# Making a batch's q and k earlier in the round, in a memory area per batch, with fewer transfers of maxima

## The chip, the core and the metric

The kernel runs on one core of a Trainium2 chip. The core has five engines that work side by side and wait for each other through semaphores: PE multiplies matrices (PEld is its loading of weights), ACT applies functions, DVE and POOL work on vectors, SP here only starts transfers. PE writes its results into PSUM banks; sixteen DMA engines move data between memory and the on-chip buffers. The metric is the time of one execution in microseconds (us).

## The reference

A model of four parts, each added onto the stream `x` of 8 batches x 512 tokens x 256 features: attention a, a mixture of experts, attention b, the same mixture of experts again. In both attentions there are 16 heads of 16 features. What matters here:

```python
# attention a, of layernorm(x)
scores = einsum('bhid,bhjd->bhij', q, k) / 4 - distance * slope[h]
scores = where(causal, scores, -inf)
out = softmax(scores) @ v  @ o_w
# attention b, of layernorm(x): k and v are rebuilt from a latent of 64 features
latent_kv = (x @ W_k + x @ W_v) @ W_down_kv
k, v = latent_kv @ W_up_k, latent_kv @ W_up_v
scores = (q @ k.T) / 16 * exp(-0.01 * abs(t_i - t_j))      # no mask
out = softmax(scores) @ v  @ W_o
```

## The kernel before

One function, `attention`, builds both attentions (`decayed` is true for b). It works through 8 rounds, one for each batch n, and a round has four groups g = 0 to 3 of four heads each. A group is a row of steps d: 4 in a, 8 in b (there are two "forms" of q in b, one for each side of the diagonal, so `forms` is 1 or 2). In this text (g, d) is step d of group g, and the steps of a group are cut into four quarters.

In each step PE makes the scores of group g (L571, L574), then a first product of the group two further on (`pass1`, L551), whose row maxima DVE takes (L862), and then it weighs v with the exponentials of the step before (L590, ACT's L751). So a group's maxima are ready when its scores come. Into this pattern the function `stages` (L148) lays, quarter by quarter, the making of the next batch: `ln` and `scale` (the layer norm: DVE, with a power on POOL, L448), `xT` (PE turns the rows, L514), `q` and `k` (L530), `v` (L539), and the finishing of the batch before: `oT`, `onT`, `y`. Each engine runs the same table in its own fixed order; nothing is reordered while it runs. PE's results of all these go through three PSUM banks in turn (`Ring`), each taken when its last reader has freed it.

q and k are needed split in a high and a low half, with other partitions than PE leaves them in. ACT writes the high half (`hi`, L726 and L729), DVE the low one (`lo`, L834 and L836), SP stores both in memory (`store_halves`, L372) and loads them, laid out for pass 1 and the scores, as the "stacks" `qst` and `kst` of a group (`load_stack`, L385 and L388). In b there are 3 buffers of `hi` and `lo` for 6 parts of a batch, in a 4 for 4: ACT waits, before it writes a buffer again, until the stores out of it have landed (`hl_out`). A stack is loaded when its group's last weighing is done (`pv_done`).

The maxima of a group take a way through memory too (`load_max`): SP stores `mhl` (L397), waits, and loads rows of it into `qst` (L403): 2 transfers in a, 8 in b, of one row each.

SP does all this in one order: in a round `load_max(n, 1)`, `load_stack(n, 3)`, the stores of q of batch n+1, `load_max(n, 2)`, the stores of k, `load_stack(n, 4)` (group 0 of the next batch), and so on. There is one memory area for q and k, so the stores of batch n+1 first wait until the last stack of batch n has landed.

POOL places v, in b adds the experts' four partial sums to x (`collect`, L468), and clears the memory into which the next experts add (`clear`, L462).

Of the kernel before, what the change touches and what calls it, by code (L numbers as in the profile page):

```python
# [91 lines left out]
def attention(nc, sem, decayed, x_res, ident, identb, maskb, w_dram, tab, qk_dram, m_dram,  # L92
# [35 lines left out]
    NMI = 2 * forms * forms  # L128
# [19 lines left out]
    def stages(g, d, first, last):  # L148
# [15 lines left out]
        return before * (not first) + now + after * (not last)  # L164
# [16 lines left out]
    def plan_round(first, last):  # L181
        plan = []
        for g in range(G):
            for d in range(ND):
# [3 lines left out]
                for stage, r in stages(g, d, first, last):  # L188
                    plan += banks_of(stage, r)
        return plan  # L190

    start = [("xT", 0), ("q", 0), ("q", 1), ("k", 0), ("k", 1), ("v", 0)]
# [4 lines left out]
    with ExitStack() as ctx:  # L197
# [43 lines left out]
        else:  # L241
# [7 lines left out]
        rings = {(first, last): Ring(rbank, plan_round(first, last))  # L249
                 for first, last in ((True, False), (False, False), (False, True))}  # L250
# [76 lines left out]
        def _(sp):  # L327
# [35 lines left out]
            def store_halves(n, j0, j1):  # L363

                if j0 == 0:
                    for g in range(G):
                        wait_alone(sp, st_ready[g], 32 * (forms + 1) * n)
                for j in range(j0, j1):
                    f, half = parts[j]
                    sp.wait_ge(lo_ready, NQK * n + j + 1)  # L370
                    for r, part in enumerate((hi, lo, hi)[:stores[j]]):
                        sp.dma_start(qk_dram[f][8 * half:8 * half + 8, r, :, :],  # L372
                                     part[j % NHL][:].bitcast(F32)).then_inc(hl_out[j % NHL], 16)

            def load_stack(n, r):
# [7 lines left out]
                for d in range(2):  # L383
                    for f in range(forms):
                        sp.dma_start(qst[f][g][32 * d:32 * d + 32, :, :].bitcast(F32),  # L385
                                     qk_dram[f][heads, 0:2].rearrange("h r d t -> (r d) h t")
                                     ).then_inc(st_ready[g], 16)
                    sp.dma_start(kst[g][32 * d:32 * d + 32, :, :].bitcast(F32),  # L388
                                 qk_dram[forms][heads, d:d + 2].rearrange("h r d t -> (r d) h t")
                                 ).then_inc(st_ready[g], 16)  # L390

            def load_max(n, r):
# [14 lines left out]
            store_halves(0, 0, NQK)  # L407
# [4 lines left out]
            def round_(n, first, last):  # L412
# [27 lines left out]
        def _(pool):  # L440
# [45 lines left out]
            def round_(n, more):  # L486
                roots(n + 1)
                for g in range(G):
                    if more and owed and g < NSUM:
                        collect(n + 2, g)  # L490
                    if g == 0:
                        place_v(n, G - 1)
                    else:
                        place_v(n + 1, g - 1)
                clear(n)

            round_(0, True)
# [8 lines left out]
        def _(pe):  # L506
# [160 lines left out]
            def round_(n, first, last):  # L667
                ring = rings[first, last]
                for g in range(G):
                    for d in range(ND):  # L670
# [9 lines left out]
                        for name, r in stages(g, d, first, last):  # L680
# [8 lines left out]
            round_(0, True, False)  # L689
            with pe.Fori(1, B - 1) as n:  # L690
                round_(n, False, False)
# [1073 lines left out]
```

## Time and profile before

| | |
|---|---|
| median of 3 runs | 3221.78 us (3218.84 to 3223.15) |
| profiled execution | 3228.63 us |
| its span, first to last instruction | 3226.7 us |
| busy, share of the span: PE, DVE, POOL, ACT | 78%, 47%, 38%, 37% |
| attention a, about | 0 to 685 us |
| attention b, about | 1420 to 2424 us |

The profile names an instruction by its line, its engine and the tiles that it writes and reads: `r_b<-kst_b,qst_b` is b's pass 1, `s_b<-qst_b,kst_b` its scores, `o_b<-pt_b,v_b` its weighing. In brackets stands how long the engine sat idle before the instruction and what it had waited for. SPq is SP's queue; its rows are the issuing of transfers, not the transfers. The granted clock of PE has two levels, 2.4 GHz (1.00) and 1.2 GHz (0.50).

### The profile page before, as it was taken

How to read it: one execution, taken by the hardware profiler on the slowest of the kernel's cores; microseconds unless marked ns; L12 is line 12 of the kernel's file. 1: busy time of each engine (PE TensorE's matmuls, PEld its weight loads, DVE VectorE, ACT ScalarE, POOL GpSimd, SP SyncE). 2: the span in 40 equal slices, each digit the busy share in tenths (PEclk: the TensorE clock that was granted, in tenths of full speed). 3: DMA queues.
4: the chain of work that ended last, by engine and by line, in shares of the span. 5: the costliest groups of instructions: out<-in, count | busy, mean ns of one | idle time of the engine just before them, and what ended most of it. 6: DMA issues, size and time to landing. Idle time of an engine off the chain costs nothing. (4 is left out here: it accounts for less than half of the span.)

```text
span 3226.7 us, 55507 instructions
## 1 busy us (share of the span) xinstructions
PE 2507.1 (78%) x13700; PEld 1578.3 (49%) x13701; DVE 1524.5 (47%) x5243; ACT 1177.8 (37%) x2439; POOL 1226.1 (38%) x1044
## 2 busy tenths in 40 slices
PE   5888988976547999944798898889885663999990
PEld 3455555544435777732344454444444342777770
DVE  4555555544433444423464565456534442444444
ACT  2333333320004555540454454445450001555550
POOL 0000000017775888851001011000004774888880
PEclk7889888887678999975898898889996776999995
DMA  6344444444366999977355656554517336999998
GB/s 175 106 116 116 112 112 112 139 155 147 113 164 129 152 151 150 151 116 159 88 134 122 132 127 138 126 120 119 133 25 231 115 113 159 149 152 149 151 139 269
DMA packets 326096, 441.28 MB, mean 137 GB/s; under 512 B 39544, under 2 KB 238600, under 8 KB 325976
## 3 DMA queue, kind: packets, MB, share of 16 engines
q1 hardware_dynamic: 212320, 268.17, 32.5%
q0 software_dynamic: 109440, 167.57, 28.7%
q10 hardware_dynamic: 4224, 4.19, 0.4%
q8 instruction: 52, 0.85, 0.1%
q14 instruction: 60, 0.49, 0.1%
HBM read 223.08 MB, written 216.78 MB: 136 GB/s over the span
## 5 line engine op out<-in xcount | busy, mean ns | idle before, releaser
L1472 POOL DMA_INDIRECT total<-ey,ext x448 | 697.5, 1557 | 196.0 <-issue 118.2
L1500 PE MATMUL ebg<-w_exp,exT 128*128 x1792 | 481.4, 391 | 35.6 <-ACT exT L1542 24.2
L862 DVE CUSTOM_DVE_ANT_0 r_b<-r_b,dwin_b 128x512 f32<-128x512 f32 x512 | 343.9, 716 | 341.6 <-PE r_b L551 340.6
L751 ACT ACTIVATE pt_b<-s_b,sfac_b 128x512 f32<-128x512 f32 (+3 forms) x512 | 380.0, 791 | 275.9 <-PE s_b L574 275.7
L1097 POOL DMA_INDIRECT xs<-rxn,idx x384 | 372.5, 970 | 166.5 <-issue 113.8
L1500 PEld LDWEIGHTS ebg<-w_exp,exT 128*128 128x128 f32 x1792 | 302.3, 190 | 158.0 <-issue 105.9
L862 DVE CUSTOM_DVE_ANT_0 r_a<-r_a,cwin_a 128x128 f32<-128x128 f32 (+3 forms) x512 | 240.1, 514 | 217.8 <-PE r_a L551 192.4
L1551 ACT ACTIVATE ey<-eby,ext 128x256 f32<-128x256 f32 x448 | 212.6, 475 | 350.8 <-DMA total<-ey,ext 297.4
L1587 DVE COPY ehT<-ebh 128x128 f32<-128x128 f32 x448 | 130.7, 292 | 363.0 <-PE ebh L1507 363.0
L571 PE MATMUL s_b<-qst_b,kst_b 104*128 104x128 f32 (+3 forms) x1024 | 285.8, 374 | 13.2 <-DMA qst_b<-m 6.4
L551 PE MATMUL r_b<-kst_b,qst_b 96*128 96x512 f32 x512 | 200.7, 477 | 117.8 <-DMA kst_b<-qk 117.7
L1512 PE MATMUL eby<-w_exp,ehT 128*128 x896 | 280.2, 394 | 1.3 <-issue 1.1
L751 ACT ACTIVATE pt_a<-s_a 128x1024 f32<-128x1024 f32 (+3 forms) x256 | 170.8, 702 | 261.5 <-PE s_a L574 261.4
L1494 PE MATMUL ebx<-ident,ext 128*128 128x128 f32 x896 | 172.5, 275 | 94.4 <-DMA ext<-xs 94.4
L571 PEld LDWEIGHTS s_b<-qst_b,kst_b 104*128 104x128 f32 x1024 | 160.9, 198 | 164.3 <-issue 98.6
L551 PE MATMUL r_a<-kst_a,qst_a 96*128 96x128 f32 (+3 forms) x512 | 172.1, 423 | 82.9 <-DMA kst_a<-qk 57.3
L455 POOL COPY v_b<-v_all_b 128x256 f32<-128x256 f32 x32 | 15.8, 497 | 556.8 <-PE o_b L590 556.0
L1578 DVE SCALAR_TENSOR_TENSOR ea<-eth,ebg 128x128 f32<-128x128 f32 x448 | 127.5, 285 | 183.9 <-ACT eth L1546 178.3
L590 PE MATMUL o_b<-pt_b,v_b 128*32 128x512 f32 (+3 forms) x2048 | 205.7, 475 | 1.7 <-ACT pt_b L751 1.2
L1542 ACT COPY exT<-ebx 128x256 f32<-128x256 f32 x448 | 167.0, 373 | 105.4 <-PE ebx L1494 96.3
L455 POOL COPY v_a<-v_all_a 128x256 f32<-128x256 f32 x32 | 12.7, 400 | 428.0 <-ACT v_all_a L736 292.1
L1494 PEld LDWEIGHTS ebx<-ident,ext 128*128 128x128 f32 x896 | 112.7, 142 | 122.1 <-DMA ext<-xs 95.2
(209 smaller groups left out, 3661.2 us busy)
## 6 DMA issues: line engine op xcount, KB each, us to landing
ext<-xs SPq DMA_DIRECT2D x448, 146.0 KB
qst_b<-qk SPq DMA_DIRECT2D x128, 256.0 KB, 5.9
qst_a<-qk SPq DMA_DIRECT2D x64, 256.0 KB, 4.9
kst_a<-qk SPq DMA_DIRECT2D x64, 256.0 KB, 5.5
total<-zrows_a POOLq DMA_DIRECT2D x32, 512.0 KB, 5.4
w_exp<-in_gu SPq DMA_DIRECT2D x4, 4096.0 KB
x_res<-total POOLq DMA_DIRECT2D x32, 512.0 KB, 6.4
qk<-hi_b SPq DMA_DIRECT2D x64, 256.0 KB
```

Source lines behind the costliest of these rows:

```text
L551: nc.tensor.matmul(bank[:, 0:cols], qst[0][g][0:96, h, qb * P:(qb + 1) * P], kst[g][0:96, h, 0:cols], start=True, stop=True).then_inc(p1_m ...
L571: nc.tensor.matmul(sbank[pair][:, hh, q0:q1], kst[g][:, h, kb * P:(kb + 1) * P], qst[f][g][:, h, q0:q1], start=True, stop=False)
L590: mm = nc.tensor.matmul(obank[32 * h:32 * h + 32, q0:q1], v[:, kb, at:at + 32], pt[d % 2][h // 2][:, h % 2, q0:q1], start=d == 0, stop=d = ...
L751: nc.scalar.activation(pt[d % 2][pair][:, :, q0:q1], sbank[pair][:, :, q0:q1], ACT.Exp, scale=sfac[:, f, kb:kb + 1] if decayed else 1.0).t ...
L862: nc.vector.tensor_tensor_reduce(out=bank[:, 0:cols], in0=bank[:, 0:cols], in1=other, scale=1.0, scalar=LOW, op0=ALU.mult if decayed else ...
L1097: nc.gpsimd.indirect_dma_start(xs_dram, bass.IndirectOffsetOnAxis(ap=idx[p][:, i, k:k + 1], axis=0), xn[p][:, i, :], None).then_inc(sent[p ...
L1472: nc.gpsimd.indirect_dma_start(totals[q % NSUM], bass.IndirectOffsetOnAxis(ap=token, axis=0), y[q % NB][:], None, compute_op=ALU.add).then ...
L1494: mm = nc.tensor.transpose(bx[q % 2][:, c, :], xt[q % NX][:, c * P:(c + 1) * P], ident[:])
L1500: mm = nc.tensor.matmul(bg[q % 2][:, :], xT[q % 2][:, c, :], w_exp[:, bass.ds(w + c * 2 * FI, 2 * FI)], start=c == 0, stop=c == DC - 1)
L1512: nc.tensor.matmul(by[q % 2][:, :], hT[q % 2][:], w_exp[:, bass.ds(w + DC * 2 * FI, D)], start=True, stop=True).then_inc(y_mm, 1)
L1542: nc.scalar.copy(xT[q % 2][:], bx[q % 2][:]).then_inc(xT_ready, 1)
L1551: nc.scalar.activation(y[q % NB][:], by[q % 2][:], ACT.Copy, scale=xt[q % NX][:, bass.ds(column, 1)]).then_inc(y_ready, 1)
```

## The change

- The stages of the next batch move in the table. `ln` and `scale` now work two batches ahead, in the last two quarters of a round (in round 0 those of batch 1 stand in the first quarter, right ahead of `xT`). `xT` goes from (0, quarter 2) to (0, quarter 0); q and k follow in quarters 1 to 3 of group 0 (in a quarters 1 and 2); in the kernel before they stood in quarter 3 and in quarters 0 and 1 of group 1.
- The memory of q and k has an area for each batch, with its place computed on SP, and the wait for the last stack is gone. SP stores all of q and k ahead of `load_max(n, 2)`.
- The maxima are stored twice side by side in b, and each form loads its rows in one transfer: 1 transfer in a, 2 in b.
- POOL's power for the norm comes last in a round, ahead of `clear`; b's four `collect` stand two each in groups 0 and 1, not one in each group.
- PE's, ACT's and DVE's loops cover one round less, and the last two rounds are written out.

```diff
@@ def attention
-    NMI = 2 * forms * forms
+    NMI = forms
+    m_rows = m_dram[:, 0:2 * forms, :]
@@ def stages
-            (0, 0): ([], [], [("ln", 0)]),
-            (0, 1): ([("oT", -1)], [], [("scale", 0)]),
-            (0, 2): ([], [], [("xT", 0)]),
-            (0, 3): ([], [], [("q", 0)] if decayed else [("q", 0), ("q", 1)]),
-            (1, 0): ([("onT", 0)], [], [("q", 1)] if decayed else [("k", 0), ("k", 1)]),
-            (1, 1): ([], [("oT", 0)], [("k", 0), ("k", 1)] if decayed else []),
+            (0, 0): ([], [], [("ln", 1), ("scale", 1)] * first + [("xT", 1)]),
+            (0, 1): ([("oT", -1)], [], [("q", 0)] if decayed else [("q", 0), ("q", 1)]),
+            (0, 2): ([], [], [("q", 1)] if decayed else [("k", 0), ("k", 1)]),
+            (0, 3): ([], [], [("k", 0), ("k", 1)] if decayed else []),
+            (1, 0): ([("onT", 0)], [], []),
+            (1, 1): ([], [("oT", 0)], []),
...
+            (3, 2): ([], [], [("ln", 2)] * more),
+            (3, 3): ([], [], [("scale", 2)] * more),
@@ SP
-            def store_halves(n, j0, j1):
-
-                if j0 == 0:
-                    for g in range(G):
-                        wait_alone(sp, st_ready[g], 32 * (forms + 1) * n)
+            def qk_rows(f, n):
+
+                return qk_dram[f][bass.ds(n, 1)].rearrange("o h r d t -> (o h) r d t")
...
@@ def load_max
-                sp.dma_start(m_dram, mhl[:].bitcast(F32)).then_inc(m_out, 16)
+                sp.dma_start(m_rows.rearrange("k (f r) t -> k f r t", r=2),
+                             mhl[:].bitcast(F32).unsqueeze(1).broadcast_to([HG * TB, forms, 2, P])).then_inc(m_out, 16)
                 sp.wait_ge(m_out, 16 * (k + 1))
                 for f in range(forms):
-                    for d in range(forms):
-                        for r in range(2):
-                            row = 96 + 4 * f + 2 * d + r
-                            sp.dma_start(qst[f][g][row:row + 1, :, :].bitcast(F32),
-                                         m_dram.rearrange("(h q) r t -> r h q t", q=TB)[r:r + 1]
-                                         ).then_inc(m_in, 16)
+                    row = 96 + 4 * f
+                    sp.dma_start(qst[f][g][row:row + 2 * forms, :, :].bitcast(F32),
+                                 m_rows.rearrange("(h q) r t -> r h q t", q=TB)).then_inc(m_in, 16)
@@ SP, a round
                 if not last:
-                    store_halves(n + 1, 0, 2 * forms)
+                    store_halves(n + 1)
                 load_max(n, 2)
                 if not last:
-                    store_halves(n + 1, 2 * forms, NQK)
                     load_stack(n, 4)
@@ POOL, a round
-                roots(n + 1)
                 for g in range(G):
-                    if more and owed and g < NSUM:
-                        collect(n + 2, g)
+                    if more and owed and g < 2:
+                        collect(n + 2, 2 * g)
+                        collect(n + 2, 2 * g + 1)
...
+                if more:
+                    roots(n + 2)
                 clear(n)
@@ hybrid_kernel
-        qk_dram = [dram(f"qk{i}", [H, 3, HD, L]) for i in range(3)]
-        m_dram = dram("m", [HG * TB, 2, P])
+        qk_dram = [dram(f"qk{i}", [B, H, 3, HD, L]) for i in range(3)]
+        m_dram = dram("m", [HG * TB, 4, P])
```

PE in the loop over b's rounds, kernel before: `wk_b` (k of the next batch) among pass 1 of group 3's stack, which is in group 1.

```order
L551 MATMUL r0_b<-kst3_b,qst0_3_b 128x512
...
L601 MATMUL r1_b<-ident,oT_b 128x128 x4
...
L530 MATMUL r2_b<-xT_b,wk_b 128x512 x2
...
L530 MATMUL r0_b<-xT_b,wk_b 128x512 x2
...
L590 MATMUL o_b<-pt10_b,v_b 32x128 x2
```

The same in the changed kernel: `wk_b` among pass 1 of group 2's stack, which is in group 0.

```order
L554 MATMUL r1_b<-kst2_b,qst0_2_b 128x512
...
L533 MATMUL r2_b<-xT_b,wk_b 128x512 x2
...
L533 MATMUL r0_b<-xT_b,wk_b 128x512 x2
...
L593 MATMUL o_b<-pt10_b,v_b 32x384 x2
...
L574 MATMUL s0_b<-qst1_0_b,kst0_b 128x512 x2
```

k stands four steps, half a group, further ahead.

SP in the same loop, kernel before: the last store of q, the maxima of group 2 (`m`), the stores of k (`qk2`), the stack of group 0.

```order
L372 DMA qk1<-lo0_b 8x16x512
...
L397 DMA m<-mhl_b 16x256
...
L403 DMA qst0_2_b<-m 1x16x128 x4
L403 DMA qst1_2_b<-m 1x16x128 x4
...
L372 DMA qk2<-hi1_b 8x16x512
...
L372 DMA qk2<-lo2_b 8x16x512
...
L385 DMA qst0_0_b<-qk0 32x4x512
```

The same in the changed kernel.

```order
L375 DMA qk1<-lo0_b 8x16x512
...
L375 DMA qk2<-hi1_b 8x16x512
...
L375 DMA qk2<-lo2_b 8x16x512
...
L400 DMA m<-mhl_b 32x1x256
...
L405 DMA qst0_2_b<-m 4x16x128
L405 DMA qst1_2_b<-m 4x16x128
...
L388 DMA qst0_0_b<-qk0 32x4x512
```

The stores of k now stand ahead of the maxima, and 8 loads of maxima have become 2.

POOL in the loop over a's rounds, changed kernel: the end of a round, with the power `rstd` between the last placing of v and the four clears. In the kernel before `rstd` is the first row of the round and the clears follow the placing of v.

```order
L455 COPY v_a<-v_all_a 128x4x4x16
L447 REGISTER_ALU
L448 TENSOR_TENSOR rstd_a<-ve_a,mhalf_a 128x4
L462 ISA
L462 DMA total0_0<-zrows_a 128x4x256
```

The clears now wait for the norm that DVE makes in quarter 2 of group 3.

## Rows read from the trace of the kernel before

**Rows 1.** The page: PE's granted clock in 40 slices of the span

```profile
PEclk7889888887678999975898898889996776999995
```

**Rows 2.** Waits of PE over the span: us in total, times, longest us

```profile
PE r_b L551 <- DMA kst_b<-qk: 117.7, 16, 27.2
PE r_a L551 <- DMA kst_a<-qk: 57.3, 15, 17.8
```

**Rows 3.** Timeline of PE, attention b, round 3: start us, us, engine, line, operation

```profile
1900.25 0.73 PE L571 MATMUL s_b<-qst_b,kst_b 104*128 104x512 f32 x2
...
1912.94 3.70 PE L530 MATMUL r_b<-xT_b,wk_b 128*128 128x512 f32 x8 [0.19 <-DVE mcol_b L862]
...
1934.94 0.73 PE L571 MATMUL s_b<-qst_b,kst_b 104*128 104x512 f32 x2
...
1946.95 1.22 PE L551 MATMUL r_b<-kst_b,qst_b 96*128 96x512 f32 x2 [10.38 <-DMA kst_b<-qk]
```

**Rows 4.** Stretches of 4 us after that wait: busy us by engine, PEclk, DMA share, GB/s

```profile
1952.00:1956.00 4.00, 4.00 (x16) 1.35 (x15) 1.40 (x4) 0.47 (x2) 0.59 (x1) 0.52 0.67 104
1956.00:1960.00 4.00, 4.00 (x37) 2.30 (x35) 2.80 (x9) 2.77 (x4) 0.00 (x0) 1.00 0.79 173
```

**Rows 5.** Timeline of SP's issues in the same round of b

```profile
1913.69 0.94 SPq L397 DMA_DIRECT2D m<-mhl_b  x1
1918.57 4.94 SPq L403 DMA_DIRECT2D qst_b<-m  x8
...
1928.15 1.40 SPq L372 DMA_DIRECT2D qk<-hi_b  x1
1934.84 0.81 SPq L385 DMA_DIRECT2D qst_b<-qk  x2
...
1937.62 0.49 SPq L388 DMA_DIRECT2D kst_b<-qk  x1
```

**Rows 6.** Timeline of PE, attention a: parts of two groups, and xT earlier

```profile
83.53 1.08 PE L514 MATMUL r_a<-ident,xn_onT_a 128*128 128x128 f32 x8
...
387.68 1.83 PE L551 MATMUL r_a<-kst_a,qst_a 96*128 96x128 f32 x4 [3.65 <-DMA kst_a<-qk]
...
405.18 3.70 PE L530 MATMUL r_a<-xT_a,wq_a 128*128 128x512 f32 x8
...
409.38 0.73 PE L571 MATMUL s_a<-qst_a,kst_a 98*128 98x512 f32 x2
...
449.77 0.66 PE L551 MATMUL r_a<-kst_a,qst_a 96*128 96x128 f32 x3
...
461.07 0.73 PE L571 MATMUL s_a<-qst_a,kst_a 98*128 98x512 f32 x2
```

**Rows 7.** Timelines of POOL and SP in a, group 3; last, the page's transfers

```profile
452.56 3.04 POOL L462 DMA_DIRECT2D total<-zrows_a  x4 [0.31 <-issue]
...
455.19 0.46 SPq L385 DMA_DIRECT2D qst_a<-qk  x1
...
458.28 1.26 SPq L388 DMA_DIRECT2D kst_a<-qk  x1
...
kst_a<-qk SPq DMA_DIRECT2D x64, 256.0 KB, 5.5
```

**Rows 8.** ACT ahead of b's first round: timeline, and its waits over the span

```profile
1473.32 0.62 ACT L726 CAST hi_b<-qf_b 128x512 fp32r<-128x512 f32 x1 [3.46 <-DMA qk<-lo_b]
...
ACT hi_b L729 <- DMA qk<-lo_b: 9.1, 2, 5.3
```

**Rows 9.** Timelines of SP and PE at the start of b's first round

```profile
1532.12 4.99 SPq L403 DMA_DIRECT2D qst_b<-m  x8
...
1538.69 1.22 PE L571 MATMUL s_b<-qst_b,kst_b 104*128 104x512 f32 x2 [6.42 <-DMA qst_b<-m]
```

**Rows 10.** Timeline of DVE: parts of the layer norm in a and in b

```profile
469.45 1.38 DVE L807 BATCH_NORM_STATS2 stats_a<-x_res 128x6 f32 x4
...
1457.07 1.66 DVE L820 TENSOR_SCALAR xn_onT_b<-x_res,mv_b,rstd_b 128x256 f32<-128x256 f32 x4 [1.16 <-POOL rstd_b L448]
```

More of the change, by code:

```diff
@@ L146, in attention, with stages @@
     QUARTER = ND // 4
-    def stages(g, d, first, last):
+    def stages(g, d, first, last, more):
         if d % QUARTER:
@@ L179, in banks_of, with plan_round @@
         return [(stage, r)] if stage in ("oT", "q", "k") else [(stage, i) for i in range(2)]
-    def plan_round(first, last):
+    def plan_round(first, last, more):
         plan = []
@@ L187, in plan_round @@
                     plan.append(("mT", g + 1))
-                for stage, r in stages(g, d, first, last):
+                for stage, r in stages(g, d, first, last, more):
                     plan += banks_of(stage, r)
         return plan
+    KINDS = ((True, False, True), (False, False, True), (False, False, False), (False, True, False))
     start = [("xT", 0), ("q", 0), ("q", 1), ("k", 0), ("k", 1), ("v", 0)]
@@ L248, in attention @@
         ring_start, ring_end = Ring(rbank, plan_start), Ring(rbank, plan_end)
-        rings = {(first, last): Ring(rbank, plan_round(first, last))
-                 for first, last in ((True, False), (False, False), (False, True))}
+        rings = {kind: Ring(rbank, plan_round(*kind)) for kind in KINDS}
         loaded = s("loaded")
@@ L665, in _, with round_ @@
                 pass1(ring_start, -1, 5, i)
-            def round_(n, first, last):
-                ring = rings[first, last]
+            def round_(n, kind):
+                ring, (first, last, _) = rings[kind], kind
                 for g in range(G):
@@ L679, in round_ @@
                             transpose_max(ring, n, g + 1)
-                        for name, r in stages(g, d, first, last):
+                        for name, r in stages(g, d, *kind):
                             stage(ring, n, name, r)
@@ L688, in _ @@
                 pe.wait_ge(kv_ready, 2)
-            round_(0, True, False)
-            with pe.Fori(1, B - 1) as n:
-                round_(n, False, False)
-            round_(B - 1, False, True)
+            round_(0, KINDS[0])
+            with pe.Fori(1, B - 2) as n:
+                round_(n, KINDS[1])
+            round_(B - 2, KINDS[2])
+            round_(B - 1, KINDS[3])
             weigh(B, -1, ND - 1)
@@ L780, in _, with round_ @@
                 act.wait_ge(loaded, LOADED)
-            def round_(n, first, last):
-                ring = rings[first, last]
+            def round_(n, kind):
+                ring, (first, last, _) = rings[kind], kind
                 for g in range(G):
@@ L788, in round_ @@
                             split_max(ring, n, g + 1)
-                        for name, r in stages(g, d, first, last):
+                        for name, r in stages(g, d, *kind):
                             stage(ring, n, name, r)
-            round_(0, True, False)
-            with act.Fori(1, B - 1) as n:
-                round_(n, False, False)
-            round_(B - 1, False, True)
+            round_(0, KINDS[0])
+            with act.Fori(1, B - 2) as n:
+                round_(n, KINDS[1])
+            round_(B - 2, KINDS[2])
+            round_(B - 1, KINDS[3])
             stage(ring_end, B, "onT", 0)
@@ L899, in stage @@
                 if name == "ln":
-                    variances(n + 1)
+                    variances(n + r)
                 elif name == "scale":
-                    scale(n + 1)
+                    scale(n + r)
                 elif name == "xT":
@@ L937, in _, with round_ @@
                 maximum(ring_start, -1, 5, i)
-            def round_(n, first, last):
-                ring = rings[first, last]
+            def round_(n, kind):
+                ring, (first, last, _) = rings[kind], kind
                 for g in range(G):
@@ L948, in round_ @@
                             copy_o(n, g - 1)
-                        for name, r in stages(g, d, first, last):
+                        for name, r in stages(g, d, *kind):
                             stage(ring, n, name, r)
-            round_(0, True, False)
-            with dve.Fori(1, B - 1) as n:
-                round_(n, False, False)
-            round_(B - 1, False, True)
+            round_(0, KINDS[0])
+            with dve.Fori(1, B - 2) as n:
+                round_(n, KINDS[1])
+            round_(B - 2, KINDS[2])
+            round_(B - 1, KINDS[3])
             copy_o(B, -1)
```

17 lines of the change are left out of this document (9 added, 8 removed).

## Prediction

> **What bounds the kernel now.** The page comes first. In the rounds of the two attentions, slices 2 to 9 and 20 to 30, the granted clock of PE is mostly at 8 tenths, while it is at 9 or more through the experts' slices 14 to 17 and 35 to 39 [rows 1]. PE is the engine that the attentions wait for, so the second view is PE's list of waits. Two lines of it matter. In b pass 1 waits 16 times for a stack that is being loaded, 117.7 us together; in a 15 times, 57.3 us [rows 2]. One wait of each, the longest, is the start of the attention, where nothing is there yet: 27.2 and 17.8 us. What is left for the rounds is 90.5 us in b and 39.5 us in a.
>
> The third view, the timeline, says which stack it is. In b PE begins group 2 at 1934.94 and then sits 10.38 us until group 0's stack of the next batch lies there [rows 3]. The reader can follow the chain back. k of that batch is multiplied from 1912.94 on [rows 3]; its last store is issued at 1928.15, the stack's first load at 1934.84 and its last at 1937.62 [rows 5], and PE goes on at 1946.95. From k's start to the landing it takes 34.0 us. SP has meanwhile, ahead of k's stores, issued the maxima of group 2: a store at 1913.69 and 8 loads in 4.94 us from 1918.57 on [rows 5].
>
> The wait costs more than its length. From the wait until about 1956 PE runs at 0.50, then at 1.00 [rows 4]; the slow stretch after the wait is about 8.9 us long, and at the full clock it would last half as long, so 4.4 us are lost.
>
> In a the larger wait stands at the start of a round, for the stack of group 2. There SP's four loads are issued from 455.19 to 459.5, the last alone taking 1.26 us, right after POOL has begun four clears at 452.56 [rows 7]. The same stretch of a group, from the first pass 1 to the next group's scores, takes 11.30 us in group 3 (449.77 to 461.07), and 21.70 us in group 0 (387.68 to 409.38), which also holds xT and q [rows 6]. With xT at 1.08 us and q at 3.70 us group 0 should take 16.1 us at the full clock. So 5.6 us are lost to the clock there.
>
> **What the change removes.** In b, k begins about 6 us ahead of group 1 (its own 3.70 us and the step behind it) and not 12.7 us after its start (1912.94 less 1900.25). The chain of 34.0 us loses the six issues of maxima that are saved, at 4.94/8 = 0.62 us each, 3.7 us together, so the stack lands about 24 us after the start of group 1. Group 1 now takes 34.7 us (1900.25 to 1934.94) and loses half of q and all of k, 1.85 and 3.7 us, so group 2 begins after 29.1 us. The stack is there 5 us early, and the wait goes. The same holds for a's short waits at group 2. The wait at the start of a round goes in both, since the clears move: they wait for the norm in quarter 2 of group 3, in a some 6 us after the old place (a quarter of group 3 is about 3 us, from the 11.30), when the four loads are nearly in. Without the clears, four issues at 0.46 us from 455.19 on and 5.5 us to landing [rows 7] give 462.5, a little after the scores at 461.07 and about when pass 1 follows. What is late next there is PE itself; if this cover fails by 1 us, it costs 1 us a round and 14 us in all.
>
> So the waits of rounds go, 90.5 and 39.5 us [rows 2]. With them goes the slow clock. In b there are seven large waits at group 2: 7 x 4.4 = 31 us. In a there are seven at a round's start and one in round 0: 8 x 5.6 = 45 us. That makes 121.5 us in b and 84.5 us in a, 206 us together.
>
> At the start of b PE waits 6.42 us for maxima, which are loaded by 8 issues of 4.99 us together [rows 9]. Two issues take 1.25 us; I count 3.7 us off. Later in the rounds nobody waits for maxima, and only the place in SP's queue counts, which is in the chain above.
>
> Here a rule speaks against the change. By the trace, loads of single rows are in use about 1.6 us after the last issue (1537.1 to 1538.69 in rows 9). The Trainium skill, "DMA: Bandwidth & Descriptors", section "Why a DMA increments its semaphore by 16 and not by 1", says that the slowest dimension of a transfer decides over how many of the sixteen DMA engines it is spread, so a load of 4 rows would run on 4. No row shows such a load. At the pace of the stack, 1.5 MB in 12.1 us over sixteen engines (rows 3 and 5), 8 KB on one engine are 1.0 us, an estimate; two such loads would take back 2 of the 3.7 us and leave the rest of the sum as it is.
>
> **What it adds.** First, the reuse of b's `hi` and `lo` buffers. q and k are now made in group 0, while SP has just issued the load of group 3's stack, 1.5 MB, and POOL runs its collects; the stores stand behind that. ACT must wait until stores have landed before it writes a buffer again, at three places of a batch, and behind a waiting ACT stand the exponentials, and for these PE's next scores; DVE's `lo` and the maxima behind it wait as well. The trace shows the wait ahead of round 0, where q and k follow each other at once and no stack stands in front: 3.46 us for one buffer, and 9.1 us for the next two [rows 8], 12.5 us together. In the rounds of before ACT never waits for it. The bounds are 0 and 12.5 us a round. Two steps of PE's work lie between the parts, and PE has about one more queued behind each, but the stack stands in front; I take 5 us, so 7 x 5 = 35 us.
>
> Second, round 0. The norm of batch 1 now stands right ahead of xT, and PE waits for it: statistics 1.38 us and the short rest of them, POOL's power 1.16 us, scaling 1.66 us [rows 10], with what is between some 5 us. A wait of that length lets the clock fall or stay low, which is between 0 and the 5.6 us of a. I take 10.6 us in a and 8 us in b, where the clock is low already (two of the scores take 1.22 us at 1538.69 [rows 9], and 0.73 us in rows 3).
>
> Third, in a's group 0 xT's copy on DVE stands behind the copy of the last group's result, and the next pass 1 needs its bank: I take 1.5 us a round, 10 us in all, between 0 and 2.
>
> The norm in quarters 2 and 3 of group 3 lies on DVE and POOL, beside PE's scores, and its price is nothing; DVE is busy for 47% of the span. The place of q's and k's area is computed on SP in a few register instructions, beside waits of SP for `lo`; 0, at most 0.1 us for each of 14 transfers.
>
> **The sum.** 206 + 3.7 - 35 - 18.6 - 10 = 146 us. The profiled execution took 3228.63 us, 1.9 us more than its span, and would take 3082.6 us. The median of the runs is 6.85 us lower, so I predict 3076 us for it. (A change within 0.2%, 6.4 us, could not be told from none here.)
>
> **The rivals.**
>
> *All of the gain arrives.* ACT's waits are hidden by the steps in between, and a's banks cost nothing: 3221.8 - 206 - 3.7 + 18.6 = 3031 us. For it speaks that in the rounds of before ACT waits for no store; against it, the stack in front of the stores.
>
> *The buffers' waits bring the slow clock back.* If ACT's wait in b's group 0 leaves PE idle as long as a's waits are now (3.65 us in rows 6), each round loses some 5 us more of idle time and 4.4 to 5.6 us by the clock, 10 us, seven times: 3146 us. For it speaks that 12.5 us stood in the trace once; against it, that PE's own queue covers a step.
>
> *The loads are bound by the DMA engines, so the wait only moves.* Then the time stays near 3215 us. In rows 4 the share of the DMA engines is 0.67 and 0.79 while loads run, and between k's last store and the first load of the stack (1929.5 to 1934.84) SP only waits for stores: the chain is one of latencies, and there is room.
>
> *Slower than before, by the same buffers.* One mechanism at one place: ACT's three waits in b's group 0. If stores behind a stack and two collects land so late that PE loses more than 146/7 = 21 us a round beyond the 5 I count, so about 26 us, the sum turns. The two bounds' upper end is 12.5 us, so it takes twice that, and each of the three waits longer than the 5.3 us that was the longest [rows 8]. A round at 40 us over gives 3320 us; this decides from 26 us on.
>
> **How the numbers follow.** The forecast with its neighbours (ACT's waits between 2 and 9 us a round) has a chance of 0.5; all of the gain 0.2; the slow clock back 0.2; bound by the DMA engines 0.04; slower 0.06. From 3022 us, a little below the second case, to 3146 us, the third, eight in ten lie inside. Faster by over 0.2%: 0.5 + 0.2 + 0.2 and half of 0.04, less a little, 0.91; within 0.2%: 0.02; slower: 0.07.
>
> **What would show each step.** In the changed kernel's list of waits pass 1's line for the stacks should keep only the two starts, about 27 and 18 us. A round of b should be some 12 us shorter, (121.5 - 35)/7, and a round of a some 11 us, (84.5 - 10)/7. The granted clock should be 1.00 through most of both attentions. ACT's list should show new waits of `hi_b` for the stores, 35 us in all if I am right, over 85 us if the third case is. In round 0 PE should wait about 5 us ahead of `xT`. SP's eight loads of maxima should be two, in about 1.2 us. The prediction is wrong if pass 1 still waits at group 2 of b, or if the clock still falls once a round.

## The result and the profile after

The changed kernel takes 3091.89 us (median of 4 runs, 3084.51 to 3093.69); the kernel before took 3220.31 us beside it (3212.08 to 3223.15). The ratio is 0.960, with a 95% interval of 0.958 to 0.962: 4% less. Foretold were 3076 us, in a range of 3022 to 3146. The profiled execution has a span of 3090.9 us, 135.8 less than before, where the sum had said 146.

By the medians the gain is 128 us. The page's row of the granted clock and PE's and ACT's lists of waits (us in total, times, longest) now read as follows; the first three lines answer to [rows 1, 2], the last to [rows 8].

```profile
PEclk7899999976769999975799999999987776999995
...
PE r_b L554 <- DMA kst_b<-qk: 26.5, 3, 25.3
PE r_a L554 <- DMA kst_a<-qk: 20.6, 2, 17.3
PE s_b L574 <- ACT pt_b L755: 31.8, 11, 6.0
PE r_a L554 <- DVE mcol_a L867: 32.4, 115, 1.3
...
ACT hi_b L730 <- DMA qk<-lo_b: 34.5, 8, 5.9
```

Of the waits for stacks only the starts are left, 25.3 and 17.3 us, one of 3.3 us in a's last round and two under 1 us in b. The line of `s_b` is the new wait: PE's scores wait for ACT's exponentials, once a round in rounds 0 to 5 of b. ACT's own line holds 3.8 us of b's start beside these six. PE's timeline shows three of the six, a's last wait for a stack, and the two waits ahead of xT in round 0.

```profile
79.85 1.97 PE L517 MATMUL r_a<-ident,xn_onT_a 128*128 128x128 f32 x8 [5.49 <-DVE xn_onT_a L825]
...
573.46 1.80 PE L554 MATMUL r_a<-kst_a,qst_a 96*128 96x128 f32 x4 [3.31 <-DMA kst_a<-qk]
...
1492.48 1.97 PE L517 MATMUL r_b<-ident,xn_onT_b 128*128 128x128 f32 x8 [5.97 <-DVE xn_onT_b L825]
1516.93 0.69 PE L574 MATMUL s_b<-qst_b,kst_b 104*128 104x128 f32 x2 [6.03 <-ACT pt_b L755]
1615.48 0.69 PE L574 MATMUL s_b<-qst_b,kst_b 104*128 104x128 f32 x2 [5.65 <-ACT pt_b L755]
...
1821.42 0.69 PE L574 MATMUL s_b<-qst_b,kst_b 104*128 104x128 f32 x2 [5.01 <-ACT pt_b L755]
```

The other three waits for ACT are 4.54, 4.44 and 4.96 us; the six make 30.6. The chain behind the one at 1821.42 can be followed in ACT's and SP's timelines.

```profile
1805.58 0.81 SPq L388 DMA_DIRECT2D qst_b<-qk x2
...
1809.76 0.71 SPq L375 DMA_DIRECT2D qk<-hi_b  x1
1810.66 0.68 SPq L375 DMA_DIRECT2D qk<-lo_b  x1
...
1819.95 0.62 ACT L730 CAST hi_b<-qf_b 128x512 fp32r<-128x512 f32 x1 [5.01 <-DMA qk<-lo_b]
1820.47 1.69 ACT L755 ACTIVATE pt_b<-s_b,sfac_b 128x768 f32<-128x768 f32 x2
```

SP issues group 3's stack from 1805.58 on and the first two stores of q behind it. These land about 9.3 us after their issue, ACT may then write the first buffer again at 1819.95, and the exponentials follow. The clock falls during that wait and stays low behind it, as the stretches show (us of PE, PEld, DVE, ACT, POOL, then PEclk, DMA share, GB/s):

```profile
1816.00:1820.00 4.00, 0.41 (x8) 0.00 (x0) 0.00 (x0) 0.05 (x1) 0.16 (x1) 0.87 0.93 250
1820.00:1824.00 4.00, 2.58 (x11) 2.26 (x12) 2.19 (x6) 3.11 (x5) 0.00 (x0) 0.50 0.60 143
1824.00:1828.00 4.00, 4.00 (x9) 1.60 (x7) 1.80 (x5) 0.60 (x1) 1.27 (x1) 0.78 0.54 190
```

At 0.50 this is 6.8 us (1.0 + 4.0 + 1.8, from the means of the three). Up to 1821.42 PE is still waiting, which is 2.5 us of it; in the 4.3 us behind, PE works at half pace and loses 2.2 us. In the six rounds the loss is 2.1 to 2.7 us each, 14 us together. Before, such a stretch, added up from windows of 2 us in the same way, was 17.1 us long in five of b's rounds, 8 or 9 of them in the wait itself, so 4.2 to 4.6 us were lost.

By sections: attention a, up to PE's first row of the routing, falls from 698.5 to 643.1 us, 55.4 less. Attention b, from POOL's first row in it to the routing, falls from 1016.7 to 938.5, 78.2 less. The rest of the program gives the remaining 2.

### The profile page after: what moved, and what is told of

It reads as the page before. It is cut to its first block and busy times, and to the rows that moved or that the text cites. A ratio compares the mean times of both kernels' runs of the same rounds, so it can differ in the third digit from the quotient of the medians.

```text
span 3090.9 us, 55154 instructions
## 1 busy us (share of the span) xinstructions
PE 2448.8 (79%) x13700; PEld 1554.0 (50%) x13701; DVE 1525.5 (49%) x5243; ACT 1175.1 (38%) x2439; POOL 1224.6 (40%) x1044
## 5 line engine op out<-in xcount | busy, mean ns | idle before, releaser
L1506 PE MATMUL ebg<-w_exp,exT 128*128 x1792 | 480.9, 391 | 34.5 <-ACT exT L1548 20.5
L574 PE MATMUL s_b<-qst_b,kst_b 104*128 104x128 f32 (+3 forms) x1024 | 280.6, 368 | 35.6 <-ACT pt_b L755 31.8
L554 PE MATMUL r_a<-kst_a,qst_a 96*128 96x128 f32 (+3 forms) x512 | 158.7, 395 | 53.6 <-DVE mcol_a L867 32.4
L593 PE MATMUL o_b<-pt_b,v_b 128*32 128x512 f32 (+3 forms) x2048 | 191.7, 446 | 1.7 <-ACT pt_b L755 1.2
```

Source lines behind the costliest of these rows:

```text
L554: nc.tensor.matmul(bank[:, 0:cols], qst[0][g][0:96, h, qb * P:(qb + 1) * P], kst[g][0:96, h, 0:cols], start=True, stop=True).then_inc(p1_m ...
L574: nc.tensor.matmul(sbank[pair][:, hh, q0:q1], kst[g][:, h, kb * P:(kb + 1) * P], qst[f][g][:, h, q0:q1], start=True, stop=False)
L593: mm = nc.tensor.matmul(obank[32 * h:32 * h + 32, q0:q1], v[:, kb, at:at + 32], pt[d % 2][h // 2][:, h % 2, q0:q1], start=d == 0, stop=d = ...
L1506: mm = nc.tensor.matmul(bg[q % 2][:, :], xT[q % 2][:, c, :], w_exp[:, bass.ds(w + c * 2 * FI, 2 * FI)], start=c == 0, stop=c == DC - 1)
```

## The experiments

Four groups of runs were made. The median of the kernel before was 3208 to 3223 us beside them, so kernels are compared by ratio to it. The table adds, from each profile, the two sections and the mean length of four inner rounds (the intervals between PE's products for v in rounds 1 to 5).

| kernel | ratio | 95% interval | a, us | b, us | round of a | round of b |
|---|---|---|---|---|---|---|
| before | 1 | | 698.5 | 1016.7 | 78.5 | 113.5 |
| changed | 0.960 | 0.958 to 0.962 | 643.1 | 938.5 | 70.7 | 102.6 |
| e1 four buffers | 0.953 | 0.951 to 0.956 | 644.9 | 911.7 | 70.7 | 98.7 |
| e2 q, k late | 0.972 | 0.968 to 0.976 | 682.2 | 928.7 | 74.1 | 102.4 |
| e3 clears first | 0.966 | 0.963 to 0.969 | 658.2 | 929.6 | 73.4 | 102.9 |
| e4 rows apart | 0.973 | 0.970 to 0.976 | 647.2 | 971.4 | 70.8 | 107.7 |
| e5 together | 0.946 | 0.942 to 0.950 | 637.7 | 903.8 | 70.7 | 98.3 |
| e6 rows alone | 0.979 | 0.973 to 0.985 | 682.4 | 953.2 | 77.0 | 105.0 |
| e7 late, four buffers | 0.970 | 0.963 to 0.977 | 681.5 | 931.0 | 75.1 | 99.4 |
| e8 late, rows apart | 0.992 | 0.989 to 0.994 | 690.0 | 975.8 | 76.0 | 105.6 |
| e9 order alone | 1.001 | 0.9995 to 1.003 | 718.5 | 994.8 | 81.8 | 111.8 |
| e10 later clears | 0.944 | 0.942 to 0.947 | 628.6 | 907.7 | 70.7 | 99.2 |

**e1: four buffers in b.**

```diff
-    NHL = 3 if decayed else 4
+    NHL = 4
```

> The changed kernel with 4 hi/lo buffers in b instead of 3. In the changed kernel PE waits for ACT once a round in b's group 0 (11 waits, 31.8 us in the list, six of them 4.4 to 6.0 us) and the clock is at 0.50 for 6.8 us around each. Theory A (ACT waits only because a buffer is still being stored): these waits go, and with them about 2.3 us of slow clock each: 31 + 14 = 45 us, about 3047 us. Rival B (the DMA engines are full in group 0, so the delay only moves): ACT waits no more, but pass 1 waits for group 0's stack at group 2 of b, and the time stays within 10 us of 3092.

Measured: 0.953, median 3059.75 us beside 3208.06. PE's list, with the line of the exponentials down from 31.8 us:

```profile
PE r_b L554 <- DMA kst_b<-qk: 40.5, 4, 35.4
...
PE s_b L574 <- ACT pt_b L755: 7.5, 15, 1.7
```

The cause of the new wait is shown: with one more buffer the six waits of 4.4 to 6.0 us are gone, and the longest of that line is 1.7 us. b gets 26.8 us shorter, not the full price of 30.6 us of waiting and 14 of slow clock. A round falls from 102.6 to 98.7 only: ACT still waits for stores, 21 us in the rounds, now ahead of the last parts of k, and PE waits for a stack once more in round 0 (3.76 us). The start of b still costs what it did, since PE's wait ahead of the products for v (`wv_b`), 8.7 us in the changed kernel and 1.8 here, has moved to the first stack (35.4 for 25.3).

**e2: q and k late.** The table of stages has q and k in their old quarters; the rest of the change stays.

```diff
-            (0, 1): ([("oT", -1)], [], [("q", 0)] if decayed else [("q", 0), ("q", 1)]),
-            (0, 2): ([], [], [("q", 1)] if decayed else [("k", 0), ("k", 1)]),
-            (0, 3): ([], [], [("k", 0), ("k", 1)] if decayed else []),
+            (0, 3): ([], [], [("q", 0)] if decayed else [("q", 0), ("q", 1)]),
+            (1, 0): ([("onT", 0)], [], [("q", 1)] if decayed else [("k", 0), ("k", 1)]),
+            (1, 1): ([], [("oT", 0)], [("k", 0), ("k", 1)] if decayed else []),
```

> The changed kernel with q and k back in the quarters of the kernel before (norm, memory areas, single transfers of maxima and the place of the clears stay). Theory A (the early k removes the wait for group 0's stack): from k's start to the stack's landing it takes about 27 us in the changed kernel and k starts some 17 us later, so pass 1 waits again at group 2 of b, 2 to 6 us a round in seven rounds, with 2 to 4.4 us of slow clock each: +30 to +70 us; ACT's waits for stores go, -45 us: 3075 to 3115 us, with kst_b<-qk back in PE's list at 15 to 45 us beyond the start's 25. Rival B (the areas and the maxima are what removed the wait): kst_b<-qk stays at the start's 25 us, and the time falls to about 3047 us.

Measured: 0.972, 3119.23 us beside 3208.06. The total lies a little above A's, but by sections neither theory fits: a loses 39.1 us, b wins 9.8. In b the waits for stacks do come back, but small:

```profile
1580.00 1.22 PE L554 MATMUL r_b<-kst_b,qst_b 96*128 96x512 f32 x2 [5.53 <-DMA kst_b<-qk]
...
1686.01 1.21 PE L554 MATMUL r_b<-kst_b,qst_b 96*128 96x512 f32 x2 [5.66 <-DMA kst_b<-qk]
1786.10 1.21 PE L554 MATMUL r_b<-kst_b,qst_b 96*128 96x512 f32 x2 [1.72 <-DMA kst_b<-qk]
```

Before they were 10.4 to 13.6 us in rounds 0 to 5 (10.38 in [rows 3]). So something other than the place of q and k has taken most of b's wait away. This asked for e6 and e8.

**e3: clears ahead of the power.**

```diff
+                clear(n)
                 if more:
                     roots(n + 2)
-                    clear(n)
```

> The changed kernel with POOL's clears ahead of the power, so at their old place after v of group 3. Theory A (the clears beside the stack's loads made a's wait at a round's start): the wait comes back at seven starts of a round, not one, some 3.5 us each with up to 5.6 us of slow clock: +25 to +55 us in a. In b the clears leave group 0's transfers alone, so ACT's waits for stores shorten by some 2 us in six rounds: -12 to -25 us. Sum 3092 to 3125 us. Rival B (the earlier stores and the fewer transfers of maxima removed a's wait): kst_a<-qk stays at about 20 us in PE's list, and the time is 3092 or less.

Measured: 0.966. Theory A holds for a in kind: its rounds get 2.7 us longer, its section 15 (A said 25 to 55), and pass 1 waits 8 times for 31.6 us (2 for 20.6), in the rounds always at their start. In b the rounds are the same within 0.3 us, and the section is 9 us shorter outside of them. Half of that lies up to round 0, where the first stack comes 2.4 us sooner and PE's wait for ACT is 1.57 us, not 6.03; the other half lies in the last round, where a stretch at 0.50 of 10.2 us (from 2279.7 on in the changed kernel) is missing. What the clears have to do with these, no row tells.

**e4: maxima row by row.**

```diff
-    NMI = forms
+    NMI = 2 * forms * forms
...
-                    row = 96 + 4 * f
-                    sp.dma_start(qst[f][g][row:row + 2 * forms, :, :].bitcast(F32),
-                                 m_rows.rearrange("(h q) r t -> r h q t", q=TB)).then_inc(m_in, 16)
+                    for r in range(2 * forms):
+                        row = 96 + 4 * f + r
+                        sp.dma_start(qst[f][g][row:row + 1, :, :].bitcast(F32),
+                                     m_rows.rearrange("(h q) r t -> r h q t", q=TB)[r:r + 1]).then_inc(m_in, 16)
```

> The changed kernel with the maxima loaded row by row again (2 loads in a, 8 in b). Theory A (the issues of maxima stand in front of the stacks and the stores in SP's order): the start of b waits 3 us longer, and in b the stack of group 3, and behind it the first stores, come 3.7 us later, so ACT's wait for stores grows by up to 3.7 us in six rounds, with more slow clock: +15 to +40 us, 3107 to 3132. Rival B (only the start of b gains from it): +3 us, 3095.

Measured: 0.973; of the loss 32.9 us lie in b and 4.1 in a. The rows show where: SP's eight issues stand ahead of group 3's stack and the stores of q, the stores leave later, and ACT's wait, and with it PE's, doubles (SP, then PE):

```profile
1814.21 5.23 SPq L406 DMA_DIRECT2D qst_b<-m  x8
1819.78 0.80 SPq L388 DMA_DIRECT2D qst_b<-qk  x2
...
1822.79 0.71 SPq L375 DMA_DIRECT2D qk<-hi_b  x1
...
1835.44 0.69 PE L575 MATMUL s_b<-qst_b,kst_b 104*128 104x128 f32 x2 [9.40 <-ACT pt_b L756]
```

**e6: the kernel before with merged maxima alone.** Only `load_max` is changed, as in the diff of the change.

> The kernel before with one part of the change alone: maxima come back in one load for each form. The norm, the clears, q and k stand where they stood, and there is one area in memory. Theory A (SyncE's run of eight row loads is what pushed the loads of group 0's stacks back, so that a large part of the second attention's wait for kst goes with the rows alone): the wait of some 12 us at the start of a round falls to 6 to 9 us, the second attention's rounds from 113 to 105 to 109 us, and the ratio is 0.975 to 0.985. Theory B (the sum of the prediction: the rows are worth 3.7 us ahead of the first group and next to nothing in a round, and q and k do the rest): rounds of 111 to 113 us, ratio 0.993 to 0.999.

Measured: 0.979 (0.973 to 0.985), faster, though not clear of 2%. Theory A holds, and the prediction's price for this part falls. A line of PE's list of waits, then SP's timeline of a round and the row of PE at its end (k is multiplied from 1764.10 on):

```profile
PE r_b L550 <- DMA kst_b<-qk: 65.1, 13, 26.5
...
1769.97 0.62 SPq L403 DMA_DIRECT2D qst_b<-m  x2
1770.70 0.61 SPq L373 DMA_DIRECT2D qk<-hi_b  x1
...
1782.07 0.79 SPq L386 DMA_DIRECT2D qst_b<-qk  x2
...
1791.54 0.72 PE L550 MATMUL r_b<-kst_b,qst_b 96*128 96x512 f32 x2 [3.80 <-DMA kst_b<-qk]
```

From k to the first load of the stack it is now 18.0 us (1782.07 less 1764.10) and not 21.9, 3.9 less, as the sum had it (3.7). But the stack lies there after 27.4 us, not 34.0: its loads take 9.5 us instead of 12.1. In the rows before, POOL began a collect of 512 KB ahead of the stack's first load at 1934.84; here the collect comes behind the load. POOL's two rows, before and here, and a stretch of before while the stack loads:

```profile
1933.50 1.26 POOL L468 DMA_DIRECT2D x_res<-total  x1 [0.27 <-issue]
...
1784.67 1.27 POOL L467 DMA_DIRECT2D x_res<-total  x1 [0.27 <-issue]
...
1940.00:1944.00 4.00, 0.00 (x0) 0.00 (x0) 0.00 (x0) 0.00 (x0) 0.00 (x0) 0.50 1.08 210
```

The DMA share of 1.08 leaves the engines no room. That the collect's place is what saves the other 2.6 us no run shows by itself, but the loading time follows it through the rounds of five kernels, as the table in the last section shows. The stretch at 0.50 is shorter with the wait, 10.2 us in four of the seven rounds, but what went is the part inside the wait: behind it PE works at 0.50 for 9.0 us in an inner round here and for 10.4 before. Of the 8.5 us of a round, 7.9 are idle time of PE (14.5 before, 6.6 here).

**e8: both undone.** q and k as in e2, maxima as in e4; what is left of the change is the early norm, the later start of the clears, the area for each batch, k's stores ahead of group 2's maxima, and the new place of the collects.

> The changed kernel with two parts undone: q and k back in their old quarters, and maxima loaded row by row. The earlier norm, the earlier clears and the area for each batch are left. Theory A (either of early q and k or merged maxima takes most of the second attention's wait for kst away, so that both gone cost more than the sum of each): that wait is back at 9 to 13 us in every round, its rounds at 108 to 113 us, ratio 0.985 to 0.996. Theory B (the two are worth what each was worth alone, and add up): ratio 0.983 to 0.987, rounds near 107 us. Theory C (the earlier clears are the larger part of the gain): 0.972 to 0.980.

Measured: 0.992, inside A's ratio, with rounds of 105.6 us that lie below B's. Its wait for `kst_b` is 5.9 to 6.9 us in the rounds, less than A's 9 to 13. Neither theory fits in full. The rows account for the wait, though. From k to the stack's first load it is 20.0 to 20.5 us in rounds 1 to 5 and not 21.9 to 22.4, and the loads take 9.3 to 9.6 us and not 12, since no collect is near them any more; 1.9 and 2.6 us of 10.7 leave 6.2. Its runs spread from 3177 to 3209 us, and the profile is of the shortest, 16 us under their median, so its sections and rounds flatter it. With it the worth of early q and k can be read twice: 43 us in a with rows apart (e8 to e4) and 39 merged (e2 to changed); in b 4 and -10.

**e9: one step of SP's order.**

```diff
                     store_halves(n + 1, 0, 2 * forms)
+                    store_halves(n + 1, 2 * forms, NQK)
                 load_max(n, 2)
                 if not last:
-                    store_halves(n + 1, 2 * forms, NQK)
                     load_stack(n, 4)
```

> The kernel before with nothing but two steps of SyncE's program exchanged: k's nine stores are issued ahead of the store and the eight row loads of group 2's maxima, and not behind them. Everything else, the row loads included, is as before. Theory A (k's stores wait in SyncE's queue, and the loads of the stack wait for the queue as well, so that an exchange brings the stores forward by some 4 to 5 us and gives most of it back when the stack comes behind the eight loads): the second attention's wait for kst falls by 2 to 4 us a round from 10.7, with rounds of 109 to 112 us; ratio 0.985 to 0.995. Theory B (the earlier clears were the reason for the shorter rounds of the kernel that has the norm and the clears early and the rest undone, 105.7 us, and the exchange of the stores is worth nothing): rounds of 113 us, 0.997 to 1.003. Theory C (the exchange is the whole reason): rounds of 106 us, ratio below 0.985.

Measured: 1.001. For b A holds: waits of 7.2 to 8.4 us in most rounds, a section 21.9 us shorter. But a pays 20 us for the same exchange (rounds of 81.8 for 78.5, with waits of 2.7 to 3.0 us for the stack at group 2 where before had 0.9 to 1.3), and nothing is left. C falls; of B the total fits, but not its reason.

**e7: q and k late, four buffers.** As e2 and e1.

> The changed kernel with q and k back in their old quarters and, in the second attention, four hi and lo buffers. Theory A (the buffers are late only because q and k stand behind the loads and clears at a round's start; where q and k come later nothing waits for them): as q and k late with three buffers, ratio 0.969 to 0.974, rounds of the second attention 101 to 104 us, kst waits of some 5 us left in a few rounds. Theory B (buffers hold q and k up wherever they stand): 0.960 to 0.966, rounds near 98 us, as early q and k with four buffers.

Measured: 0.970, with b at 931.0 us, where late q and k with three buffers had 928.7: A, though its rounds of 99.4 us are shorter than A's. Early q and k are worth 19 us in b (931.0 to 911.7) only when the fourth buffer is there.

**e5: three additions.** Four buffers, and:

```diff
-            (0, 0): ([], [], [("ln", 1), ("scale", 1)] * first + [("xT", 1)]),
+            (0, 0): ([], [], [("xT", 1)]),
+            stage(ring_start, -1, "ln", 2)
+            stage(ring_start, -1, "scale", 2)
```

and the clears of the last round but one at the end of POOL's program.

> The changed kernel with three additions: four hi and lo buffers in the second attention too (as in the run before), the norm of batch 1 made ahead of round 0 while TensorE waits for the first stacks, and, in the last round but one, the clears on GpSimd at the place that the other rounds now give them. Theory A (the norm is what round 0 pays, and the start has room for it): the two waits in front of xT in round 0, 5.5 and 6.0 us, go, with some 5 us of slow clock behind them, and the wait of 3.3 us with its slow clock at the start of the first attention's last round: about 18 us below four buffers alone, so a ratio of 0.946 to 0.949 to the kernel before (four buffers alone: 0.953). Theory B (VectorE and GpSimd have no room at the start either, so that the norm delays the first maxima by what it saves): 0.952 to 0.955, with TensorE's waits in front of the first groups longer by some 10 us in all.

Measured: 0.946, 3053.88 us beside 3220.84: A for the norm. The waits ahead of xT in round 0 are gone; against e1, a is 7.2 us shorter and b 7.9. The clears missed: they still began at the start of the last round, and the wait there stayed.

```profile
578.34 1.83 PE L555 MATMUL r_a<-kst_a,qst_a 96*128 96x128 f32 x4 [4.06 <-DMA kst_a<-qk]
```

**e10: those clears later.** A wait on POOL for the last round's first output group.

> The kernel with the three additions, and the clears of the last two rounds held until the last round's first group is done, since in that kernel they still began at the start of that round, beside four loads of a stack. Theory A (the clears make the stack late there): the last waits for a stack, 4.06 us in the first attention and 3.12 us in the second, go, with 3 to 8 us of slow clock behind each; 8 to 18 us less, ratio 0.941 to 0.944. Theory B (the stack is late by its own place in SyncE's queue): the waits stay, ratio 0.945 to 0.948.

Measured: 0.944. In the list one wait of each attention for a stack is left, the start:

```profile
PE r_b L556 <- DMA kst_b<-qk: 34.5, 1, 34.5
PE r_a L556 <- DMA kst_a<-qk: 17.3, 1, 17.3
```

a wins 9.1 us, as A said; b loses 3.9, since the first maxima came later this time (PE waits 9.1 us for them, 5.6 in e5). The intervals of e5 and e10 overlap: of the kernels that compute the reference this one has the lowest ratio (median 3045.09 us beside 3223.12), but not by more than the measurement tells.

**e11: a's norm in group 0.** The stages `ln` and `scale` of a stand at (0, quarter 2) and (0, quarter 3); POOL's power moves with them, and a's clears wait until the stack of group 2 has landed. The buffer of the norm is used for the output in between, so the kernel computes xT from other values; its time stands for the order of the work alone.

> The kernel with the later clears and, in the first attention alone, the norm of the batch after next made beside k in group 0 (quarters 2 and 3) instead of in the last two quarters of group 3; GpSimd's power moves with it, and its clears wait until the stack of group 2 has landed, so that they begin about where they began. Theory A (the statistics, 1.40 us on VectorE, stand ahead of a maximum that TensorE waits for, once a round, 1.31 us, and the slow clock of 6.8 us in three of the rounds follows from that wait; in group 0 TensorE's longer work covers them): the waits of 1.3 us go, rounds of the first attention fall from 70.7 to 68 to 69.5 us, 8 to 18 us in all, ratio 0.939 to 0.942. Theory B (VectorE is as late in group 0, or the clock falls there for TensorE's own pauses): the waits move to group 0, rounds of 70 to 72 us, ratio 0.943 to 0.947.

Measured: 0.9475 (0.945 to 0.950), not below e10's: B. The waits moved along, and grew a little, as PE's timeline shows:

```profile
306.94 0.49 PE L561 MATMUL r_a<-kst_a,qst_a 96*128 96x512 f32 x1 [1.71 <-DVE mcol_a L874]
```

## Why the prediction was right, and where it was not

**Total and range.** 146 us were foretold and 135.8 measured between the profiled executions (128 between the medians), b 82 and 78, a 64 and 55. The terms below are less good than their sum; that it comes so close is in part luck, since misses of either sign partly cancel.

**The waits of the rounds.** That they go held (90.5 and 39.5 us, but for 3.3 in a's last round). In that round the clears were left at their old place, since a round without a next norm has no power ahead of them; the sum had let them move in every round. e10 shows the price, 9 us.

**Who takes them away: the step that failed.** The prediction gave b's 121.5 us to the early k, and 3.7 us in a round to the saved issues of maxima. By e2 and the changed kernel, early q and k are worth nothing in b with three buffers (102.4 and 102.6 us a round), and by e6 the merged maxima alone are worth 63.5 us there, 8.5 a round. The chain was read rightly up to the issue of the stack (3.9 us measured). Left out were two things: the stack loads some 2.5 us faster when no collect runs ahead of it, and the short second wait of a round, 1.6 to 2.0 us, falls to 0.2. The change itself takes the collects out of the way, which the prediction listed but did not price; it saw room on the DMA engines in rows 4, but these stretches lie behind the wait, and during the loads the share is 1.08. In the changed kernel the merged issues have another worth, which the sum did not have: they stand ahead of the stores of q, and undoing them costs 5.1 us a round (e4).

The wait of 10.7 us is a sum of steps, and edits share them: the order of the stores takes 2 us (e8, e9), the saved issues 4 (e6), the collect 2.5, which either merging or the collects' new place gives, but only once. That makes 8.5, and e2, which has all three, keeps 1.7 to 2.5 in five of its seven rounds. So the shares of the edits do not add up: of before's 113.5 us, merging takes 8.5, what e8 has left of the change 7.9, both 11.1 (e2), all with early q and k 10.9.

**a's rounds.** By place both parts do what was foretold: with late q and k pass 1 waits at group 2 (e2, but for the last round), with early clears at a round's start (e3). By size they do not. The prediction gave most of a's 84.5 us to the clears; taking them back costs 15 us (e3), and taking early q and k back 39 to 43. A round of a got 7.8 us shorter, where 11 were foretold.

**The buffers.** Foretold were 5 us a round for ACT's wait, seven times; measured 5.1 (30.6 us on PE), six times. The mechanism was right; the size was a choice between 0 and 12.5 us, and that it fits so well is luck. Its second price was missing: the clock falls at each such wait, 2.1 to 2.7 us lost a time. A clock that still falls once a round was the prediction's own last mark of being wrong, and in rounds 0 to 5 of b it does; the second rival, with the slow clock back, was partly there. It had priced the clock at 4.4 to 5.6 on a wait twice as long. What the first rival, all of the gain, holds of the buffers was built as e1: it gave 27 us and not the 45 of its theory A, as the start of b and the rest of the round kept part.

**Round 0.** Foretold 10.6 and 8 us, measured by e5 against e1 7.2 and 7.9, with waits of 5.5 and 6.0 us.

**The norm at no price.** It was put in group 3 "beside PE's scores" at nothing. DVE's timeline in a shows the price:

```profile
354.16 1.40 DVE L812 BATCH_NORM_STATS2 stats_a<-x_res 128x6 f32 x4
...
356.28 0.30 DVE L867 CUSTOM_DVE_ANT_0 r_a<-r_a,cwin_a 128x128 f32<-128x128 f32 x1
```

The maximum at 356.28 stands behind the statistics, and PE waits for it 1.31 us at 356.69, in each of six rounds; behind it the clock is at 0.50 in four of them, 6.8 us three times and 13.6 once, of which half is lost. That is 8 us and some 17 of clock (in the kernel before, the clock fell in every round of a, for 13.6 to 17.1 us). The 10 us that the sum held for a's group 0 (xT's copy) stand in no row: the waits there are 0.2 to 0.4 us. So the 10 us held for a price that did not come cover, by luck, a part of the 25 that came where nothing was held. e11 shows that the price follows the norm.

**The maxima at b's start.** 3.7 us foretold; PE's wait falls from 6.42 to 3.49 us, 2.9. The two issues take 0.62 us and not 1.25 (from 1479.47 on), but the rows are in use 2.6 us after the last of them (PE at 1482.68), where single rows took 1.6. The Trainium skill, "DMA: Bandwidth & Descriptors", section "Why a DMA increments its semaphore by 16 and not by 1", had been read as a load of four rows that runs on four DMA engines and so lands later. The 1.0 us agrees with that in direction and is half of the 2 us that were weighed; on how many engines the load ran, no row tells.

## What to carry to other kernels

When a wait is to be shortened, list everything that stands in the chain in front of it, transfers of other queues too, then ask what each edit gives alone and what it gives after the others: here two parts took 6 and 4.6 of the same 10.7 us, with one step in common, and the third, early q and k, paid with three buffers only in the other attention. An edit that moves work behind a busy transfer queue needs buffers for the time that its stores will stand there; a fourth buffer was worth more than half a per cent. A term "hidden beside PE" has to be looked up at the instruction that PE waits for, since even 1.3 us on DVE came back each round with a stretch of slow clock behind it.

## What the runs showed of the hardware

A load of four rows was cheaper for SP to issue than a load of one. The views of the line that loads the maxima, of before and of the changed kernel (nanoseconds of an issue, least, median and most):

```profile
L403 SPq DMA_DIRECT2D qst_b<-m x256: 482/589/1489, 1532.1 to 2387.6; - x128
```

```profile
L405 SPq DMA_DIRECT2D qst_b<-m x64: 242/267/591, 1479.5 to 2250.4; - x64
```

So eight become two, and each of the two takes less than half: 4.3 us less in SP's queue where the sum had 3.7. The store ahead of them, which now writes the maxima twice, takes 0.3 us more (median 611 for 313 ns). What is left, 4.0 us, is about what e6 shows (3.9).

A stack of 1.5 MB took 9 to 12 us to load, depending on a collect of 512 KB that POOL starts beside it. The table takes b's rounds 1 to 5, and of before also the last load of a group 0, which has no collect near it.

| rounds of | the collect begins, against the stack's first load | first load to pass 1, us |
|---|---|---|
| before | 1.3 to 1.8 us ahead | 12.0 to 12.3 |
| e9 | 0.3 to 1.0 us behind | 11.2 to 11.9 |
| e6 | 2.4 to 2.6 us behind | 9.5 to 10.5 |
| before, last | none within 15 us | 9.5 |
| e2, e8 | none within 15 us | 9.3 to 9.8 |

The clock did not need a long wait to fall. In attention a it went to 0.51 right behind a wait of 1.31 us (at 356.69):

```profile
354.00:356.00 2.00, 1.38 (x15) 1.12 (x11) 1.90 (x10) 0.74 (x2) 0.00 (x0) 1.00 0.86 166
356.00:358.00 2.00, 1.31 (x10) 0.64 (x11) 1.93 (x9) 0.00 (x0) 1.67 (x2) 1.00 0.01 1
358.00:360.00 2.00, 2.00 (x9) 1.04 (x8) 1.74 (x6) 1.02 (x1) 2.00 (x4) 0.51 0.64 227
```

Why the fall comes in four of the rounds, with 1.2 to 1.3 us in all six, stays open.
